# Expert rows as two bf16 planes, transposed by DMA instead of on TensorE

### What does this kernel compute?

```python
h = _layernorm(x) * (1 + ca) + sa
x = x + ga * attn(h)             # q 8 x 64, one k and v; softmax over 1024 keys; Wout; layer norm
h = _layernorm(x) * (1 + cb) + sb
logits = jnp.einsum('btd,ed->bte', h, router_w)
expert_ids = jnp.argmax(softmax(logits), axis=-1)
mask = one_hot(expert_ids, 8)
u = jnp.square(relu(jnp.einsum('btd,edh->ebth', h, expert_fc)))     # 128 -> 512
out_e = jnp.einsum('ebth,edh->ebtd', u, expert_proj)                # 512 -> 128
x = x + gb * jnp.einsum('ebtd,bte->btd', out_e, mask)
```

### Which lines change?

The row's first 128 floats now hold `h2` as two planes of 128 bf16 values, the high parts (written by ScalarE) and the rest (written by GpSimd), made from a tile `h2_f` that VectorE writes. In the expert stage each block is loaded by two DMAs, the planes and the remaining 260 floats. SyncE's queue then transposes the planes of two blocks, 128 x 512 bf16, by one DMA from SBUF to SBUF, 4 blocks ahead; `up` reads the result. The transposition on TensorE, the copy on ScalarE and the subtraction on VectorE per block are gone. Row numbers are read into registers four at a time. Declarations of semaphores are left out below.

```diff
@@ -19,7 +19,8 @@
 RING = 4
 BR = 8
 UP_AHEAD = 2
-T_AHEAD = 3
+T_AHEAD = 4
+T_RING = 3
 LD_AHEAD = 6
 
 
...
@@ -118,6 +119,7 @@
         x_res = sb("x_res", [P, D])
         yg = sb("yg", [P, D])
         pay = sb("pay", [P, PR, W])
+        h2_f = sb("h2_f", [P, D])
         t_f = sb("t_f", [P, D])
         h2T = sb("h2T", [P, P])
 
...
@@ -164,12 +166,15 @@
         past = free[:, 0:E * J1].rearrange("p (e j) -> p e j", e=E)
         past_j = free[:, E * J1:2 * E * J1].rearrange("p (e j) -> p e j", e=E)
         tri_n = free[:, 2 * E * J1:2 * E * J1 + E * E].rearrange("p (e f) -> p e f", e=E)
-        b_in = q_T[:].rearrange("p a c h n -> p (a c h n)").bitcast(F32)[:, 0:BR * W].rearrange("p (k w) -> p k w", k=BR)
+        free = q_T[:].rearrange("p a c h n -> p (a c h n)").bitcast(F32)
+        WR = W - D
+        n1, n2 = BR * WR, BR * WR + BR * D
+        b_in = free[:, 0:n1].rearrange("p (k w) -> p k w", k=BR)
+        b_pl = free[:, n1:n2].rearrange("p (k w) -> p k w", k=BR)
+        hT = free[:, n2:n2 + T_RING * 2 * D].bitcast(BF16).rearrange("p (r k n) -> p r k n", r=T_RING, k=4)
         free = probs[:].rearrange("p r n -> p (r n)")
         relu = free[:, 0:2 * HID].rearrange("p (k h) -> p k h", k=2)
         act2 = free[:, 2 * HID:4 * HID].rearrange("p (k h) -> p k h", k=2)
-        hT = sb("hT", [P, 2, P])
-        hT_lo = sb("hT_lo", [P, 2, P], BF16)
         y_g = sq[:, 0:2 * D].rearrange("p (k d) -> p k d", k=2)
         y_fin = qkv[:].rearrange("p a n -> p (a n)")[:, 0:4 * D].rearrange("p (k d) -> p k d", k=4)
         tok_i = sb("tok_i", [P, 4, 1], U32)
...
@@ -408,12 +414,35 @@
                     turn_qk(t - 2, 0, t - 2, 0)
             turn_qk(TB - 1, 0, TB - 1, 0)
 
+            bases = {}
+
+            def load_bases(j):
+
+                regs = nc.values_load_multi_w_load_instructions(
+                    row_tab[0:1, j:j + 4], engines=[mybir.EngineType.SP], min_val=0, max_val=E * CAP,
+                    skip_runtime_bounds_check_because="the table is clamped to the last region when it is written")[1]
+                for k in range(4):
+                    bases[j + k] = regs[k]
+
             def load(j):
 
                 k = j % BR
+                if j % 4 == 0:
+                    load_bases(j)
                 wait(sp, f_yf, j + 1 - BR)
-                base = sp.value_load(row_tab[0:1, j:j + 1], min_val=0, max_val=E * CAP)
-                sp.dma_start(b_in[:, k, :], rows_dram[bass.ds(base, P), :]).then_inc(f_ld[k], 16)
+                sp.dma_start(b_pl[:, k, :], rows_dram[bass.ds(bases[j], P), 0:D]).then_inc(f_lp[k], 16)
+                sp.dma_start(b_in[:, k, :], rows_dram[bass.ds(bases[j], P), D:W]).then_inc(f_ld[k], 16)
+
+            def turn_pair(j):
+
+                if j % 2:
+                    return
+                k, r = j % BR, (j // 2) % T_RING
+                for n in range(min(2, NBLK - j)):
+                    wait(sp, f_lp[k + n], 16 * (j // BR + 1))
+                sp.wait_ge(f_F, j - 2 * T_RING + 2) if j >= 2 * T_RING else None
+                sp.dma_start_transpose(hT[:, r, :, :], b_pl[:, k:k + 2, :].bitcast(BF16).rearrange("p k d -> p (k d)")
+                                       ).then_inc(f_T[r], 16)
 
             def macro(b, par, m):
                 M = b * TB + m
...
@@ -447,9 +476,11 @@
                         sp.wait_ge(s_sc[k], 16 * ((GT * (EARLY_G + 1) - 1 - k) // PR + 2))
                     for j in range(LD_AHEAD):
                         load(j)
+                    for j in range(T_AHEAD):
+                        turn_pair(j)
                 for s in range(NS):
                     for j in tail_turns(M, s):
-                        stages(j, (load, LD_AHEAD)) if j >= 0 else None
+                        stages(j, (load, LD_AHEAD), (turn_pair, T_AHEAD)) if j >= 0 else None
 
             sweep(sp, macro)
 
...
@@ -466,7 +497,7 @@
                     for k in range(PR):
                         sp.wait_ge(s_sc[k], 16 * (NT // PR + 1))
                     sp.wait_ge(f_fill, 16 * E)
-                stages(j, (load, LD_AHEAD))
+                stages(j, (load, LD_AHEAD), (turn_pair, T_AHEAD))
             for k in range(4):
                 sp.wait_ge(f_sc[k], 16 * len(range(k, NBLK, 4)))
 
...
@@ -489,6 +520,7 @@
 
                 pool.wait_ge(s_dest, grp + 1).then_inc(s_go, 1)
                 pool.wait_ge(s_tok, q + 1).then_inc(s_go, 1)
+                pool.wait_ge(s_plo, q + 1).then_inc(s_go, 1)
                 pool.wait_ge(s_gt[k], 16 * b).then_inc(s_go, 1)
                 scatter(rows_dram, dest_i[:, (k // GT) % 2, k % GT:k % GT + 1], pay[:, k, :]).then_inc(s_sc[k], 16)
 
...
@@ -537,6 +569,11 @@
                 both = cols(ta, r1)
                 if both:
                     rsqrt_1(M + 9, both)
+                if known(M - 6, 0, NT):
+                    k2 = (m - 6) % PR
+                    wait(pool, s_phi, M - 5)
+                    rows = pay[:, k2, 0:D].bitcast(BF16)
+                    g.tensor_tensor(rows[:, D:2 * D], h2_f[:], rows[:, 0:D], ALU.subtract).then_inc(s_plo, 1)
                 finish_at(M, 2)
                 if m % 4 in (2, 3) and known(M - 10, 0, NT) and not (after_last(b) and m == 6):
                     grp = group_of(b, m)
...
@@ -683,12 +720,6 @@
             high_v(TB - 1, (TB - 1) % 2, 0, TB - 1, 0)
             high_parts(TB - 1, TB - 1)
 
-            def copy_hT(j):
-                wait(act, f_T, j + 1)
-                wait(act, f_F, j - 1)
-                wait(act, f_hL, j - 1)
-                a.copy(hT[:, j % 2, :], ps_o[:, j % 2, 0:P]).then_inc(f_hT, 1)
-
             def do_relu(j):
                 wait(act, f_F, j + 1)
                 wait(act, f_sq, j - 1)
...
@@ -700,7 +731,7 @@
                 a.activation(act2[:, j % 2, :], relu[:, j % 2, :], ACT.Square).then_inc(f_sq, 1)
 
             def expert_turn(j):
-                stages(j, (copy_hT, T_AHEAD), (do_relu, UP_AHEAD), (square, UP_AHEAD))
+                stages(j, (do_relu, UP_AHEAD), (square, UP_AHEAD))
 
             def macro(b, par, m):
                 M = b * TB + m
...
@@ -720,6 +751,7 @@
                         wait(act, s_jh, r2 + 1)
                         wait(act, s_jl, r2)
                         a.copy(h2T[:], ps_m1[:, 0:P]).then_inc(s_h2T, 1)
+                        a.copy(pay[:, (m - 6) % PR, 0:D].bitcast(BF16)[:, 0:D], h2_f[:]).then_inc(s_phi, 1)
                     if s == 2 and known(r1, 0, NT):
                         wait(act, s_jy, r1 + 1)
                         wait(act, s_yn, r1)
...
@@ -1028,26 +1060,20 @@
                     dve.wait_ge(f_m2, 13)
                     v.tensor_scalar(row_tab[:, aft], row_f[:, aft], float(E * CAP), None, ALU.min).then_inc(f_m2, 1)
 
-            def split_hT(j):
-                wait(dve, f_hT, j + 1)
-                wait(dve, f_F, j - 1)
-                v.tensor_tensor(hT_lo[:, j % 2, :], hT[:, j % 2, :], top(hT[:, j % 2, :]), ALU.subtract
-                                ).then_inc(f_hL, 1)
-
             def finish(j):
 
                 k = j % BR
                 wait(dve, f_sc[j % 4], 16 * (j // 4))
                 wait(dve, f_ld[k], 16 * (j // BR + 1))
-                v.tensor_copy(tok_i[:, j % 4, :], b_in[:, k, TOK:TOK + 1])
+                v.tensor_copy(tok_i[:, j % 4, :], b_in[:, k, TOK - D:TOK - D + 1])
                 wait(dve, f_D, j + 1)
-                v.tensor_tensor(y_g[:, j % 2, :], ps_s[:, 1, j % 2, 0:D], b_in[:, k, 2 * D:3 * D], ALU.mult
+                v.tensor_tensor(y_g[:, j % 2, :], ps_s[:, 1, j % 2, 0:D], b_in[:, k, D:2 * D], ALU.mult
                                 ).then_inc(f_yg, 1)
                 wait(dve, f_yg, j + 1)
-                v.tensor_tensor(y_fin[:, j % 4, :], y_g[:, j % 2, :], b_in[:, k, D:2 * D], ALU.add).then_inc(f_yf, 1)
+                v.tensor_tensor(y_fin[:, j % 4, :], y_g[:, j % 2, :], b_in[:, k, 0:D], ALU.add).then_inc(f_yf, 1)
 
             def expert_turn(j):
-                stages(j, (split_hT, T_AHEAD), (finish, 0))
+                stages(j, (finish, 0))
 
             def macro(b, par, m):
                 M = b * TB + m
...
@@ -1076,7 +1102,9 @@
                         if known(r2, 0, NT):
                             wait(dve, s_t2, r2 + 1)
                             wait(dve, s_r3, r2 + 1)
-                            v.scalar_tensor_tensor(out=pay[:, k2, 0:D], in0=t_f[:], scalar=rs_3[:, 0:1],
+                            wait(dve, s_jh, r2)
+                            wait(dve, s_plo, r2)
+                            v.scalar_tensor_tensor(out=h2_f[:], in0=t_f[:], scalar=rs_3[:, 0:1],
                                                    in1=rows_f[:, p2, 1, :], op0=ALU.mult, op1=ALU.add).then_inc(s_h2, 1)
                         if known(r1, 0, NT):
                             wait(dve, s_sc[k1], 16 * ((b if m >= 5 else b - 1) + 1))
...
@@ -1252,28 +1280,20 @@
             fc_flat = fc_sb[:].rearrange("p e h -> p (e h)").bitcast(BF16)
```

(28 more changed lines are left out.)

### Where does the old version spend its time?

The page is one execution under the profiler, slowest core; times in us unless marked ns, Lnnn a source line. Parts: engine busy times, 40 slices in busy tenths (PEclk is TensorE's granted clock), DMA queues, the critical chain, the costliest instruction groups (busy, mean ns, idle before and its releaser), DMA issues.

```text
span 1334.7 us, 38118 instructions
## 1 busy us (share of the span) xinstructions
PE 1279.7 (96%) x13420; PEld 968.8 (73%) x13420; DVE 1163.3 (87%) x2656; ACT 907.0 (68%) x1572; POOL 781.1 (59%) x663
## 2 busy tenths in 40 slices
PE   5699999999999999999999999999999999999997
PEld 2366777777777777777777777777777777788996
DVE  6789999999999999999999999999999889765443
ACT  4566777777767777767777777777676666556664
POOL 4534555756666666666575757575657464655444
PEclk8699999999999999999999999999999999999998
DMA  2422221212221122211121212121212011145542
GB/s 66 92 66 57 49 62 35 54 32 48 48 49 45 45 51 49 45 41 46 39 52 31 57 43 57 33 57 39 57 31 51 17 34 45 39 128 147 167 125 64
DMA packets 137754, 76.55 MB, mean 57 GB/s; under 512 B 93625, under 2 KB 131150, under 8 KB 137568
## 3 DMA queue, kind: packets, MB, share of 16 engines
q1 hardware_dynamic: 130944, 56.99, 19.3%
q0 software_dynamic: 6624, 17.12, 3.7%
HBM read 34.37 MB, written 19.18 MB: 40 GB/s over the span
## 4 chain that ended last, share of the span: by engine, by line
PE 60%; DVE 21%; issue 11%; POOL 4%; ACT 2%; DMA 0%; DVEq 0%; POOLq 0%; SPq 0%; ACTq 0%
PE ps_s L1202 20%; PE ps_o L1394 11%; PE ps_o L1397 10%; DVE rest L1065 8%; PE ps_s L1286 5%; PE ps_m L1212 3%; PE ps_m L1318 3%; PE ps_s L1274 3%; DVE qs L831 2%; POOL rq L501 2%; PE ps_s L1276 2%; DVE qn L813 1%; DVE ss L804 1%; PE ps_m L1362 1%; DVE st L766 1%
## 5 line engine op out<-in xcount | busy, mean ns | idle before, releaser
L664 ACT ACTIVATE probs<-ps_s 128x1024 f32<-128x1024 f32 x512 | 523.9, 1023 | 223.0 <-PE ps_s L1202 222.4
L1065 DVE TENSOR_TENSOR rest<-probs 128x1024 bf16<-128x1024 f32 x512 | 639.6, 1252 | 1.8 <-ACT probs L664 0.9
L1202 PE MATMUL ps_s<-q_T,k_T 128*128 128x512 f16 x2048 | 527.7, 380 | 6.9 <-issue 6.9
L1394 PE MATMUL ps_o<-v_hl,probs 128*128 128x129 bf16 x4096 | 520.9, 220 | 10.2 <-DVE rest L1065 6.5
L1397 PE MATMUL ps_o<-v_hl,rest 128*128 128x129 bf16 x4096 | 520.4, 220 | 0.0
L1394 PEld LDWEIGHTS ps_o<-v_hl,probs 128*128 128x128 bf16 x4096 | 398.9, 98 | 91.2 <-DVE rest L1065 28.2
L1397 PEld LDWEIGHTS ps_o<-v_hl,rest 128*128 128x128 bf16 x4096 | 401.1, 98 | 50.7 <-issue 0.3
L506 POOL TENSOR_TENSOR o_sum<-o_raw 128x256 f32<-128x256 f32 x128 | 141.2, 1103 | 261.8 <-ACT o_raw L717 261.2
L1202 PEld LDWEIGHTS ps_s<-q_T,k_T 128*128 128x128 f16 x2048 | 192.4, 100 | 132.9 <-issue 10.0
L501 POOL TENSOR_TENSOR rq<-zz,power 128x10 f32<-128x10 f32 x64 | 176.1, 2752 | 48.7 <-DVE zz L806 48.7
L486 POOL DMA_INDIRECT routed_rows<-pay,dest_i x64 | 99.5, 1555 | 55.6 <-issue 55.3
(11 more groups left out here) (180 smaller groups left out, 1578.0 us busy)
## 6 DMA issues: line engine op xcount, KB each, us to landing
q_T<-routed_rows SPq DMA_DIRECT2D x71, 194.0 KB, 2.5
x_in<-in_L_attn_x_dram SPq DMA_DIRECT2D x64, 64.0 KB, 2.4
x_res<-in_L_attn_x_dram SPq DMA_DIRECT2D x64, 64.0 KB
pay<-mod_rows SPq DMA_DIRECT2D x64, 64.0 KB, 3.3
pj_in<-n_L_ffn_expert_proj_dram SPq DMA_DIRECT2D x8, 256.0 KB, 3.9
fc_sb<-in_L_ffn_expert_fc_dram SPq DMA_DIRECT2D x8, 256.0 KB, 4.1
routed_rows<-filler SPq DMA_DIRECT2D x8, 194.0 KB, 3.8
rows_f<-mod_rows SPq DMA_DIRECT2D x8, 192.0 KB, 3.7
```

Of the source, the lines that this page charges most:

```text
L664: a.activation(probs[:, k % RING, :], ps_s[:, k % 2, :, :].rearrange("p k n -> p (k n)"), ACT.Exp).then_inc(s_exp, 1)
L1065: v.tensor_tensor(rest[:, s % RING, :], pr, top(pr), ALU.subtract).then_inc(s_rest, 1)
L1202: last = te.matmul(ps_s[:, s2 % 2, jc, :], k_T[:, kp, part, ch * P:(ch + 1) * P], q_T[:, kp, half, h, :], start=(part == 0), stop=(part == 1))
L1394: te.matmul(o, top(probs[:, s1 % RING, :])[:, cols_], vv, start=(jj == 0 and jc == 0 and it % 2 == 0), stop=False, skip_group_check=True)
```

### How long did it take before?

| | before |
|---|---|
| time, median of 3 (lowest to highest) | 1338.16 us (1337.02 to 1338.62) |
| profiled execution: its time, its span | 1336.39 us, 1334.7 us |
| busy: PE, DVE, ACT, POOL | 1279.7, 1163.3, 907.0, 781.1 us |
| stretch 100 to 1100 us (attention): PE, DVE, ACT, POOL busy | 991.77, 948.31, 712.58, 616.30 us |
| stretch 1260 to 1300 us (experts alone): PE, DVE, ACT, POOL busy | 40.00, 18.16, 26.78, 18.61 us |
| share of 16 DMA engines in those two stretches | 0.20, 0.47 |
| per block, experts alone: copy after the transposition (ACT), low part (DVE) | 0.25 us, 0.29 us |
| a block's load, 194 KB: median from issue to landing | 2.5 us |
| transposition by DMA of 128 x 256 keys, of 128 x 1024 queries: issue to landing | 2.4 us, 3.1 us |

### Faster or slower?

Slower: a run takes 0.68% more time than it did.

The kernel after takes 1346.37 us (1344.10 to 1349.13, 4 runs) against 1337.59 us before (1336.07 to 1338.62): the ratio is 1.0068, with an interval from 1.0049 to 1.0086, so it is 8.8 us slower.

The account below looks back on a forecast made before the run. SyncE's queue, at about 2.1 us per block, was to cancel TensorE's gain; about 2 us for 55 blocks, 2 us for fillers and a little for the attention summed to 4 to 5 us: 1342 us, range 1330 to 1355.

Parts of the forecast that it names:

- the sum: Whole kernel: queue's loss in the steady blocks, fillers and attention together make it 4 to 5 us slower.
- The size of the gain: TensorE in the expert blocks: removing the transposition saves 0.11 us per block, at most 6 to 8 us.
- Which part of the queue's cycle binds: SyncE's queue, expert blocks: landing 2.5 us, transposition 1.23 and gaps; with row numbers some 4.2 us per pair on average.
- The other side: Expert stage: transpositions find rows landed, TensorE keeps 1.96 us per block, kernel takes 1332 us; chance of faster 0.30.
- The fillers: SyncE's queue, expert stage: eight filler DMAs add 8 x 0.53 us, of which half shows, 2 us.
- The steady blocks: Expert blocks running alone after the attention: the queue costs 0.03 us in each of 55, about 2 us.
- The attention: Attention stage: ScalarE's copy and GpSimd's subtraction per tile fit in idle time; 0 to 3 us allowed.

Follow-up runs that it names:

- The expert stage alone: Changed kernel without the attention's copy and subtraction, the planes a constant written once: 1342.17 us against 1337.66 for the kernel before, ratio 1.0036.

### Why was the prediction right in direction and half right in size?

It said 1342 us, slower, within 1330 to 1355; measured were 1346.37 against 1337.59 us, 8.8 us slower where 4 to 5 were forecast. The expert stage cost what was forecast, 4.5 us for 4, in part by luck. The attention cost 3.5 us where the sum had left it 0 to 1.

**The main cause: the queue of SyncE has no time left in the expert stage.** Before the change it issued one load per block and waited 43 us in 105 for finished blocks. After it, it issues two loads per block and a transposition per pair, and waits 4.2 us in 129. From 1284.42 to 1317.87 us eight pairs take it 4.18 us each, 2.09 us per block, while TensorE could do one in about 1.95 on average (2.07 before, less 0.12). Two runs show it. With the planes loaded 8 blocks ahead and no longer held back by the wait for a finished block, but the same DMAs from the same queue, the kernel took 1340.11 us, 6.3 less than the changed kernel; the queue then needs 3.83 us per pair, 1.92 per block, no more than TensorE and with nothing to spare. With ScalarE issuing the second load and the fillers as well it took 1332.99, another 7.1 us less with the same bytes, against 1337.35 before. There SyncE waits 34.9 us in 120 for TensorE. So about half lay in what the loads wait for and half in how much this one queue issues. The prediction named the cause ("That is TensorE's old pace or a little worse, so the gain is gone") and it holds.

**The size of the gain: right.** It put the transposition on TensorE at 0.11 us per block, the distance between two starts, and not at the 0.27 us of its row, so 6 to 8 us in all. Undisturbed, a block went from 1.965 to 1.84 us. In the run with the relieved queue the kernel is 4.4 us faster than before. Its attention still has the subtraction; if that costs 3.5 us there too, the gain is 7.9 us.

**Which part of the queue's cycle binds: the right size by luck.** The prediction summed 2.5 us for the landing of the load just issued and 1.23 us for the transposition, with gaps and row numbers 4.2 us per pair on average. The measured 4.18 us has this size but another content. In the kernel's order the load issued just ahead is not one that the transposition needs; the latest of those was issued one block earlier, and the queue waits only 1.1 us in 129 for landings. What fills the cycle is the queue's own work. A pair without row numbers takes 3.49 us (1292.78 to 1296.27) for four loads and a transposition, and every second pair has 0.3 more for reading row numbers. That alone would be about 3.7 us per pair, 1.83 per block, below TensorE's 1.95. The rest is mostly that four of the eight transpositions from 1284.42 us on hold the queue for 1.7 to 2.3 us instead of 1.2, 3.0 us in all or 0.4 per pair. The landing wait is real in another order: with planes 8 ahead and transposition 6 ahead it was 10.9 us, the cycle 4.5 us per pair and the time 1346.32 us.

**The other side, 1332 us if the transposition finds its rows landed: not so.** With planes 8 ahead and transposition 4 ahead it found them landed every time, and the kernel took 1340.11 us. The 1332 needed the lighter queue too (1332.99).

**The fillers: about right.** They were given 8 x 0.53 us, of which 2 us were to show. With the fillers issued by ScalarE and nothing else changed the kernel took 2.4 us less, a difference about as large as its noise. The sum left out the reading of their eight row numbers, 3 us in which the queue issues no DMA. In the profile blocks 21 to 32 lose 7.9 us, but 3.2 of it before the reading can matter.

**The steady blocks: the total about right, by luck.** They were to lose 0.03 us each, 2 us. The expert stage alone cost 4.5 us, and 2.4 of it went with the fillers, which leaves 2.1. But no block loses 0.03 us. In the profile the first 20 gain 2.2 us, blocks 21 to 25 lose 3.2, and blocks 33 to 70 gain 1.2, at 2.06 us where they are held up and 1.84 where not.

**The attention: the term that was mis-sized.** It was allowed 0 to 3 us, of which the sum took 0 to 1, because the copy and the subtraction "fit in idle time". Both, added to the kernel before, cost 3.5 us; the copy alone cost nothing (1337.16 against 1337.69 us). So it is the subtraction on GpSimd, an engine that was 59% busy before. Where it overlaps VectorE's `t_a`, that operation takes 511 ns instead of 340, on an engine that is busy 948 of 1000 us: 0.51 to 0.52 us in the 37 turns with overlap, 0.34 to 0.38 in the 27 without, in one trace. The Trainium skill, "SBUF — State Buffer", section "SBUF: two separate sides", says that VectorE and GpSimd share a pair of ports as an exclusive lock, and that a VectorE operation with two inputs in SBUF can be blocked by a GpSimd operation that reads SBUF. The trace agrees: `t_a` reads `x_in` and `rows_x`, and it is 171 ns longer only where it overlaps the subtraction, which reads SBUF. The lengthening adds up to 37 x 0.17 = 6.3 us of VectorE's time. That the 3.5 us are this delay handed on to the end of the attention is a reading. Against a path through GpSimd's own results speaks that VectorE waits for them 1.1 us in 1000 both with the subtraction and without. Shown is that the 3.5 us come and go with the subtraction.

**What was not the cause.** The capacity of the DMA engines: with the relieved queue they are busier (0.75 against 0.70 of the stretch) in the faster kernel. The bytes of the transposition: with a quarter of them the changed kernel took 1344.16 us, 2.2 us less, within the noise, and in the chain of waits the transposition still landed 3.4 to 4.1 us after its issue.

**Left open.** ScalarE issues on a queue of its own, so its run gave the transfers a second queue as well as taking instructions from the first; the two effects were not separated, nor were the second load and the fillers. A loop of waits over four blocks (finish, load, transposition, up, down) stands in the chain of the changed kernel. The run that was to test it, with transpositions six blocks ahead, took 1346.32 us but brought the landing waits with it. The run without those, at 1340.11 us, is free of the loop's tie to the finished block and 6.3 us faster, so the loop has a share in the loss; how the 6.3 us arise from waits of only 3.1 us on the queue was not followed further. Why some transpositions hold SyncE's queue for 1.7 to 2.3 us was not tried; it may be work of the queue or a hold-up by its transfers under way, and without it, by the 1.83 us per block above, the queue would keep TensorE's pace. The two parts measured alone, 3.5 and 4.5 us, leave 0.8 us of the 8.8, which is within the intervals.

### What carries over to other kernels?

An engine that only issues DMAs has a budget too: add up its issues, transpositions and register reads per iteration, compare with the iteration, and look at how long it waits before the change, since that is all there is to spend. Then look at what each issue waits for: the same DMAs, with the loads no longer held back by the end of an iteration, took 6.3 us less. Work moved off TensorE by its row's 0.27 us may be worth 0.11, and what replaces it must fit on every engine that it touches, VectorE included when it goes to GpSimd. Profiles of two executions say where a difference arises; how large it is, the medians must say.

### What was not expected of the hardware?

- A DMA transposition from SBUF to SBUF held the issuing queue for 1.2 us with 128 x 512 values and 1.1 us with 128 x 128 (medians). Where it stood in the chain of waits it landed 3.8 to 4.3 us after its issue with the first size and 3.4 to 4.1 with the second. In the run with transpositions six blocks ahead, where each landing could be followed, the median was 2.7 us (2.3 to 4.5).
- Reading eight numbers into SyncE's registers kept its queue from issuing for 3.1 us (1230.24 to 1233.32): one load of all eight, 0.78 us, then a register operation and a check of the bounds for each, 0.25 us apart. The four numbers of the loads, read without that check, took 0.31 us.
- A plain load takes 0.33 to 0.34 us of issue in the median (once 2.0 us) whether it brings 64, 130 or 194 KB, so splitting one in two doubles the price on the queue.
- GpSimd's subtraction of 128 x 128 values lengthened one VectorE operation by half, from 340 to 511 ns, wherever the two overlapped, and cost 3.5 us in 64 turns.
